# A recommendation tower on one core: four table lookups among the products in place of two

### Which function is being tuned?

```python
# B = 2048 samples, D = 128, 26 sparse features (tables of 1000 to 125000 rows), all float32
combined = concat([dense[:, None, :], tbl_0[ids[:, 0]], ..., tbl_25[ids[:, 25]]], axis=1)   # B x 27 x 128
z = einsum('bfd,bgd->bfg', combined, combined)            # the products of each sample's features
z = concat([dense, z[:, iu, ju]], axis=1)                 # 351 pairs above the diagonal
h = concat([z, dense], axis=1)
h = maximum(h @ W_top1 + b_top1, 0)                       # layer 1: 607 x 512
h = maximum(h @ W_top2 + b_top2, 0)                       # layer 2: 512 x 256
y = h @ W_top3                                            # result: 256 x 1
```

### What does the change do?

While chunk c's products are made, lookups 0 to 3 of chunk c+1 are done, where it was 0 and 1. Three of them fill the three Fps banks; the fourth uses the first bank of layer 1 (Lps), behind layer 1's last reader of it, and layer 1 of the next chunk waits until that lookup is evicted. The eight transpose groups follow lookups 4 to 9, two of these lookups with two groups each; chunk 0 keeps one group after each of lookups 2 to 9. Layer 2's first half moves ahead of the fifth piece of products, and the lookups stand behind pieces 4, 6, the result, and 7; in chunk 0 they stand behind pieces 2, 4, 6 and 7. ScalarE copies the dense feature after lookup 3 instead of first. The rest of the diff is bookkeeping of banks.

```diff
--- before.py
+++ after.py
@@ -39,20 +39,37 @@
 DENSE = U
 SLOTS = [s + 1 for s in LOOKUPS] + [0] + [s + 1 for s in GATHERED]
 
-
-TRANSPOSES_AFTER = {2: (0, 0), 3: (0, 1), 4: (0, 2), 5: (0, 3), 6: (1, 0), 7: (1, 1), 8: (1, 2), 9: (1, 3)}
-FILLS = []
-for _u in range(U):
-    FILLS.append(("lookup", _u))
-    if _u in TRANSPOSES_AFTER:
-        FILLS.append(TRANSPOSES_AFTER[_u])
-NF = len(FILLS)
 FBANKS = 3
 SPREADS = (U + 1) // 2
+
+
+
+AHEAD = 4
+AHEAD_IN_LAYER_BANK = 3
+
+
+FIRST_TRANSPOSES = {2: [(0, 0)], 3: [(0, 1)], 4: [(0, 2)], 5: [(0, 3)], 6: [(1, 0)], 7: [(1, 1)], 8: [(1, 2)], 9: [(1, 3)]}
+TRANSPOSES = {4: [(0, 0)], 5: [(0, 1), (0, 2)], 6: [(0, 3)], 7: [(1, 0), (1, 1)], 8: [(1, 2)], 9: [(1, 3)]}
+
+
+def transposes_after(c, u):
+    return (TRANSPOSES if c else FIRST_TRANSPOSES).get(u, [])
+
+
+
+FILLS = []
+for _c in range(CHUNKS):
+    _turn = 0
+    for _u in range(U):
+        for _fill in [("lookup", _u)] + transposes_after(_c, _u):
+            if _c and _fill == ("lookup", AHEAD_IN_LAYER_BANK):
+                FILLS.append((_c, _fill, "layer 1"))
+            else:
+                FILLS.append((_c, _fill, _turn % FBANKS))
+                _turn += 1
+PLACE = {(c, fill): i for i, (c, fill, bank) in enumerate(FILLS)}
+NF = len(FILLS) // CHUNKS
 assert NF == U + TILES * NT and NG == 4 * NT
-
-
-AHEAD = 2
 
 
 SQ = P // QUAD
@@ -195,8 +212,9 @@
         def group_index(c, h, t):
             return (c * TILES + h) * NT + t
 
-        def fill_bank(fill):
-            return FILLS.index(fill) % FBANKS
+        def fill_bank(c, fill):
+            bank = FILLS[PLACE[c, fill]][2]
+            return Lps[:, 0, :] if bank == "layer 1" else Fps[:, bank, :]
 
         def layer1_bank(c, n):
 
@@ -349,7 +367,7 @@
             def lookup_out(c, u):
                 fill = ("lookup", u)
                 act.wait_ge(looked_up, looked_up_by(c, u, HALVES - 1))
-                act.activation(features[:, :, u], Fps[:, fill_bank(fill), 0:CHUNK], ACT.Copy
+                act.activation(features[:, :, u], fill_bank(c, fill)[:, 0:CHUNK], ACT.Copy
                                ).then_inc(features_out, 1)
 
             def transpose_out(c, h, t):
@@ -357,7 +375,7 @@
                 slot = DENSE + 1 + TGROUPS[t][0]
                 act.wait_ge(transposed, transposed_by(c, h, t))
                 act.activation(features[:, h * P:(h + 1) * P, slot:slot + n],
-                               Fps[:, fill_bank((h, t)), 0:n * P].rearrange("d (f b) -> d b f", f=n),
+                               fill_bank(c, (h, t))[:, 0:n * P].rearrange("d (f b) -> d b f", f=n),
                                ACT.Copy).then_inc(features_out, 1)
 
             def dense_out(c):
@@ -432,19 +450,20 @@
                 if u + 2 < U:
                     table_hi(u + 2)
                 lookup_out(0, u)
-                if u in TRANSPOSES_AFTER:
-                    transpose_out(0, *TRANSPOSES_AFTER[u])
+                for group in transposes_after(0, u):
+                    transpose_out(0, *group)
             act.wait_ge(w1d_summed, 1)
             weights_hi(0, W1D[:, 0, :], wraw[:, 0:N1])
             for r in range(ROUNDS):
                 products_to_sbuf(0, r)
             act.wait_ge(small_landed, 16)
             for c in range(1, CHUNKS):
-                dense_out(c)
                 for u in range(U):
                     lookup_out(c, u)
-                    if u in TRANSPOSES_AFTER:
-                        transpose_out(c, *TRANSPOSES_AFTER[u])
+                    if u == AHEAD_IN_LAYER_BANK:
+                        dense_out(c)
+                    for group in transposes_after(c, u):
+                        transpose_out(c, *group)
                     if u == 4:
                         last_k_tile_back(c - 1, (0, 1))
                     if u == 5:
@@ -545,9 +564,9 @@
             weights_lo(0, W1D[:, 1, :], wraw[:, 0:N1], W1D[:, 0, :])
             one_hot(1, 1)
             for c in range(1, CHUNKS):
-                for u in range(AHEAD, U):
+                for u in range(ONEHOTS, U):
                     one_hot(c, u)
-                    if c == 1 and u == 4:
+                    if c == 1 and u == 5:
                         weights_lo(1, W1[:, 1, 0:2, :], wraw[0:KR, :].rearrange("p (k n) -> p k n", k=2),
                                    W1[:, 0, 0:2, :])
                     if c == 1 and u == 8:
@@ -576,12 +595,13 @@
         @block.tensor
         def _(pe):
             def wait_for_bank(c, fill):
-                i = FILLS.index(fill)
-                if i >= FBANKS:
-                    pe.wait_ge(features_out, c * NF + i - FBANKS + 1)
-                elif c:
-                    former = [n for n in range(NF) if n % FBANKS == i][-1]
-                    pe.wait_ge(features_out, (c - 1) * NF + former + 1)
+                i = PLACE[c, fill]
+                former = [n for n in range(i) if FILLS[n][2] == FILLS[i][2]]
+                if former:
+                    pe.wait_ge(features_out, former[-1] + 1)
+                if FILLS[i][2] == "layer 1" and c >= 2:
+
+                    pe.wait_ge(h1_out, (c - 2) * NB1 + 3)
 
             def look_up(c, u):
                 fill = ("lookup", u)
@@ -592,7 +612,7 @@
                     pe.wait_ge(onehot_ready, looked_up_by(c, u, half))
                     for k in range(half * KH, (half + 1) * KH):
                         for part in range(PARTS):
-                            last = pe.matmul(Fps[:, fill_bank(fill), 0:CHUNK], tbl[:, u, part, k, :],
+                            last = pe.matmul(fill_bank(c, fill)[:, 0:CHUNK], tbl[:, u, part, k, :],
                                              onehot[u % ONEHOTS][:, k, :],
                                              start=(k == 0 and part == 0), stop=(k == VK - 1 and part == PARTS - 1))
                     last.then_inc(looked_up, 1)
@@ -602,7 +622,7 @@
                 pe.wait_ge(x_landed[i % XGROUPS], 16 * 4 * (i // XGROUPS + 1))
                 wait_for_bank(c, (h, t))
                 for n, s in enumerate(TGROUPS[t]):
-                    last = pe.transpose(Fps[:, fill_bank((h, t)), n * P:(n + 1) * P], X[:, i % XGROUPS, n, :], ident[:, :])
+                    last = pe.transpose(fill_bank(c, (h, t))[:, n * P:(n + 1) * P], X[:, i % XGROUPS, n, :], ident[:, :])
                 last.then_inc(transposed, 1)
 
             def products(c, g):
@@ -666,8 +686,8 @@
 
             def feature_fills(c, u):
                 look_up(c, u)
-                if u in TRANSPOSES_AFTER:
-                    transpose_group(c, *TRANSPOSES_AFTER[u])
+                for group in transposes_after(c, u):
+                    transpose_group(c, *group)
 
             def spread_first_indices():
                 pe.wait_ge(ident16_ready, 1)
@@ -684,38 +704,42 @@
             pe.wait_ge(pad_zeroed, 1)
 
             pe.wait_ge(first_lidx_ready, FBANKS)
+            for u in range(U):
+                feature_fills(0, u)
+            products(0, 0)
             for u in range(AHEAD):
-                feature_fills(0, u)
-            for c in range(CHUNKS):
+                products(0, 2 * u + 1)
+                if u < AHEAD - 1:
+                    products(0, 2 * u + 2)
+                feature_fills(1, u)
+            for c in range(1, CHUNKS):
                 for u in range(AHEAD, U):
                     feature_fills(c, u)
-                if c == 0:
-                    for g in range(6):
-                        products(0, g)
-                    feature_fills(1, 0)
-                    products(0, 6)
-                    feature_fills(1, 1)
-                    products(0, 7)
-                    continue
                 if c == 1:
                     pe.wait_ge(w_lo, 4)
                     pe.wait_ge(small_landed, 16)
+
+                pe.wait_ge(features_out, PLACE[c, ("lookup", AHEAD_IN_LAYER_BANK)] + 1)
                 pe.wait_ge(xd_ready, c)
                 pe.wait_ge(xp_ready, c)
                 for n in range(NB1):
                     layer1(c - 1, n)
                     products(c, n)
+                layer2(c - 1, 0)
                 products(c, 4)
-                layer2(c - 1, 0)
+                if c < LAST:
+                    feature_fills(c + 1, 0)
                 products(c, 5)
                 layer2(c - 1, 1)
                 products(c, 6)
                 if c < LAST:
-                    feature_fills(c + 1, 0)
+                    feature_fills(c + 1, 1)
                 result(c - 1)
                 if c < LAST:
-                    feature_fills(c + 1, 1)
+                    feature_fills(c + 1, 2)
                 products(c, 7)
+                if c < LAST:
+                    feature_fills(c + 1, 3)
             pe.wait_ge(xd_ready, CHUNKS)
 
             pe.wait_ge(features_out, NF * CHUNKS)
```

### What does the profiler show before the change?

How to read it: one execution, slowest core, us unless ns; L and a number is a source line. 1 busy time by engine, 2 the same in 40 slices (tenths; PEclk the granted TensorE clock), 3 DMA queues, 4 the chain that set the end, 5 groups by cost and what they waited for, 6 DMA issues and landing times.

```text
span 378.3 us, 14291 instructions
## 1 busy us (share of the span) xinstructions
PE 336.0 (89%) x6250; PEld 310.8 (82%) x6250; DVE 246.2 (65%) x727; ACT 173.3 (46%) x293; POOL 252.5 (67%) x267
## 2 busy tenths in 40 slices
PE   3766559987999999999999999999999999999556
PEld 2766549986889998999989988999899998998454
DVE  5999835977359943897189835894389718942021
ACT  5756222643426553555345442655255534544304
POOL 5777777777777777777777777777777777700020
PEclk9999988996999999999999999999999999999969
DMA  7866542663226422553235322652255224500310
GB/s 201 229 172 179 172 111 52 214 193 77 63 62 208 133 65 67 198 126 80 73 137 157 112 72 56 211 138 56 68 197 133 78 69 140 145 9 3 142 38 0
DMA packets 35066, 43.85 MB, mean 116 GB/s; under 512 B 16935, under 2 KB 27065, under 8 KB 35005
## 3 DMA queue, kind: packets, MB, share of 16 engines
q1 hardware_dynamic: 22636, 25.07, 21.1%
q0 software_dynamic: 8320, 16.92, 18.1%
q10 hardware_dynamic: 4048, 0.97, 1.2%
HBM read 32.39 MB, written 10.53 MB: 113 GB/s over the span
## 4 chain that ended last, share of the span: by engine, by line
PE 72%; POOL 8%; DMA 6%; issue 6%; ACT 5%; SPq 2%; DVE 1%; ACTq 0%; DVEq 0%
PE Fps L595 30%; PE Gps L618 14%; PE Lps L638 9%; POOL X L329 8%; PE Fps L605 6%; PE Mps L651 5%; PE Lps L633 4%; SPq L233 2%; PE Mps L656 2%; PE Mps L663 2%; DMA Z<-late 2%; ACT XT L367 1%; DMA wraw<-in_w_pairs_dram 1%; DMA wraw<-in_w_dram 1%; ACT XT L352 1%
## 5 line engine op out<-in xcount | busy, mean ns | idle before, releaser
L329 POOL DMA_INDIRECT X<-in_tbl_dram,idx x256 | 249.2, 973 | 79.8 <-issue 77.1
L498 DVE TENSOR_SCALAR onehot<-lidx,rows 125x256 fp32r<-125x256 f16 x640 | 200.9, 387 | 55.1 <-PE Fps L595 53.4
L595 PE MATMUL Fps<-onehot,tbl 125*128 125x256 f32 x1280 | 176.4, 291 | 11.7 <-ACT XT L359 7.0
L595 PEld LDWEIGHTS Fps<-onehot,tbl 125*128 125x128 f32 x1280 | 161.1, 194 | 17.5 <-ACT XT L359 8.2
L352 ACT ACTIVATE XT<-Fps 128x256 f32<-128x256 f32 x80 | 53.4, 710 | 58.7 <-PE Fps L595 56.3
L618 PE MATMUL Gps<-XT 128*32 128x27 f32 x4096 | 55.5, 197 | 6.0 <-issue 4.7
L618 PEld LDWEIGHTS Gps<-XT 128*32 128x32 f32 x4096 | 46.7, 111 | 16.4 <-issue 6.5
L359 ACT ACTIVATE XT<-Fps 128x512 f32<-128x512 f32 x64 | 47.9, 748 | 5.8 <-PE Fps L605 5.8
L605 PE MATMUL Fps<-ident,X 128*128 128x128 f32 x256 | 39.4, 276 | 9.1 <-DMA X<-in_tbl_dram,idx 6.7
L638 PE MATMUL Lps<-XPR,W 117*128 117x256 f32 x270 | 39.3, 292 | 8.7 <-DVE XPR L572 8.7
L374 ACT ACTIVATE late<-Gps 128x432 f32<-128x432 f32 x32 | 30.3, 947 | 31.0 <-PE Gps L618 30.4
(11 more groups left out here) (44 smaller groups left out, 112.3 us busy)
## 6 DMA issues: line engine op xcount, KB each, us to landing
Z<-late SPq DMA_DIRECT2D x8, 864.0 KB, 3.6
late<-in_lookup_tables_dram SPq DMA_DIRECT2D x10, 448.0 KB
X<-in_tbl_dram,idx POOLq DMA_INDIRECT x256
Z<-late SPq DMA_DIRECT2D x8, 416.0 KB
lidx<-ids_dram SPq DMA_DIRECT2D x7, 384.0 KB, 4.5
lidx<-ids_dram SPq DMA_DIRECT2D x7, 256.0 KB, 3.4
late<-Z SPq DMA_DIRECT2D x60, 29.2 KB
D<-in_dense_dram SPq DMA_DIRECT2D x8, 128.0 KB
```

The source lines that it names most:

```text
L329: pool.indirect_dma_start(X[:, i % XGROUPS, n, :], None, a[f"tbl_{GATHERED[s]}"], bass.IndirectOffsetOnAxis(idx[:, c * TILES + h, s:s + 1], 0)
L498: last = dve.tensor_scalar(onehot[u % ONEHOTS][:, k, :], lidx[0:VP, u, :], rows[:, k:k + 1], None, ALU.is_equal)
L595: last = pe.matmul(Fps[:, fill_bank(fill), 0:CHUNK], tbl[:, u, part, k, :], onehot[u % ONEHOTS][:, k, :], start=(k == 0 and part == 0), st ...
```

### What were the times without the change?

| what | value |
|---|---|
| time, median of 3 runs | 382.29 us (381.52 to 384.1) |
| the profiled execution: its own time | 380.42 us |
| its span | 378.3 us |
| granted TensorE clock, share of full | 0.972 |
| TensorE busy (PE) | 336.0 us, 89% |
| GpSimd busy (POOL) | 252.5 us, 67% |
| VectorE busy (DVE) | 246.2 us, 65% |
| ScalarE busy (ACT) | 173.3 us, 46% |

### Faster or slower?

The kernel now needs 2.4% more time.

The changed kernel takes 391.82 us (median of 6 runs, 390.25 to 392.96) beside 382.12 us for the kernel before; the ratio is 1.0237, with a 95% interval from 1.0202 to 1.0272. It is slower. Runs more than 1.5% above the fastest of their kernel are left out of medians and ratios.

A forecast was written before the change was run, and what follows sets the result against it. The prediction took TensorE to bound the kernel from 89 us, gathers before. Added waits of 0.4 + 0.4 + 0.9 less gains of 0.6 and 0.1 made +1.0 us a chunk, +6 over chunks 2 to 7: 388.3 us, range 381.5 to 392.5.

The forecast's parts named there:

- The sum for a chunk: Per chunk, 0.4 + 0.4 + 0.9 - 0.6 - 0.1 = +1.0 us; chunks 2 to 7 make +6, so 388.3 us.
- the wait for Z: After lookup 4, ScalarE arrives before Z lands, delaying lookup 5's eviction and lookup 6: 0.4 to 1.4 us, say 0.9.
- the doubled transposes: Where two transpose groups follow a lookup, the next waits for its bank: 1.1 us against 0.71, 0.4 us twice a chunk.
- six waits: The +1.0 us a chunk counted once in each of chunks 2 to 7, +6 us in all.
- the theory that was first put to the test: Theory A: ScalarE's too-early wait for Z holds lookup 5's eviction; doubled groups behind lookups 8 and 9 leave 391 to 392 us.
- hole after the products removed: After a chunk's products, the first transposes' 0.34 us wait for ScalarE and slow first pair go: 0.6 us a chunk gained.
- products behind a lookup run faster: A piece of products behind a lookup takes 0.64 to 0.69 us instead of about 0.85: maybe 0.1 us a chunk gained.
- what chunks 0 and 1 gain is waited away: Before 89 us gathers bound the kernel; chunk 1's last transposes wait 2.54 us for one, so the new order gains nothing there.
- The limit by the gathers: If the added waits vanish, gathers, last issued at 329.6 for transposes at 336.4, allow some 4 us of gain: 378.3 us.

### Why the prediction came out right, with its largest wait too small

**The direction and the range.** It said 388.3 us, between 381.5 and 392.5, and slower by over 1% with a chance of 0.60. It was 391.82 us against 382.12. The sum for a chunk had the right terms: the wait for Z was taken too small and the doubled transposes too large. It had no term for the end of the kernel, where 3.4 of the 11.9 us between the two traces lie; and it counted six waits where five show in the chunks' lengths.

**The main cause.** ScalarE issues the DMAs that read the products (Z) back, and before the first of them it waits until Z has been stored. It does both in the order of its program, between two evictions. Since one more lookup is done before the products' end, and two of the transpose groups that stood ahead of this point now come behind it, ScalarE reaches it some 3 us earlier, before Z has landed; it stands, then issues two reads for 1.6 us, and only then evicts lookup 5. Lookup 6 was given the very bank of lookup 5, so TensorE stands too: 1.27 to 2.34 us in each of chunks 2 to 7, 9.6 us in all, and all the idle time listed for TensorE from 100 to 350 us. With nothing changed but the place of these reads, one lookup later, the kernel takes 381.66 us, ratio 0.9987 to the kernel before: all that the change had cost (9.7 us) comes back, and the mean chunk is 40.88 us again. In the old kernel, the reads moved two lookups forward make 398.06 us of 382, so the wait costs time without the change too.

**What was missing from the theory.** The early wait alone isn't the cause; the bank is its second half. With the doubled transposes moved behind the last two lookups, ScalarE still stood for Z, but lookup 6 had a free bank and the kernel took 383.03 us. The prediction had both halves in its sum (lookup 6 stands behind lookup 5's eviction), but the theory that was first put to the test counted only one, and expected no gain from that move.

**The terms, for a chunk.**

| term | predicted | measured |
|---|---|---|
| hole after the products removed | -0.6 us | gone; -0.6 |
| products behind a lookup run faster | -0.1 | -0.1 (chunk 3 from layer 1 to the products' end: 23.36 less a lookup of 2.1, against 21.38) |
| next lookup waits behind a doubled transpose group, twice | +0.8 | +0.5 (0.94 where two groups take 0.71) |
| wait for Z and two issues | +0.9 | +1.7 (1.60 idle on average, 0.1 more beside it) |
| sum | +1.0 | +1.5; the chunks grew by 1.57 (40.88 to 42.45) |

With the reads of Z one lookup later the mean chunk is back at 40.88 us; read that way the wait is worth all the 1.57 us and the other terms cancel.

The term that was most mis-sized is the wait for Z. The estimate was that its wrapped part lands 5.5 to 6.5 us after the products' end; it landed at 6.2 to 7.3. The stores were slower than in the kernel before: from the issue of the 864 KB store to the first read behind it, which waits for it, chunks 2 to 7 took 4.32 us on average, and 3.75 in the kernel before. Why isn't shown. ScalarE's first issue began 6.3 to 7.4 us after that end, so it was free at 8.1 us on average where the middle of the estimate was 7.6. That is 0.5 of the 0.8 us that the term is short; another 0.2 is that lookup 5's eviction was wanted at 6.5 us and not at 6.7 (lookup 5 ended 6.3 us after the products). The turn behind doubled transposes cost less than said, 0.23 us for 0.4: TensorE went on 0.04 us after the eviction (208.04 to 208.08), where 0.2 was assumed.

**The beginning.** That what chunks 0 and 1 gain is waited away held: layer 1 of chunk 1 starts at 89.74 us, 89.09 before. From there to chunk 2's layer 1 both kernels take 43.04 us, though the change has one of its six waits in it (1.55 us). The granted clock makes up for it: the same 780 matmuls keep TensorE busy for 42.63 us before and 41.41 in the change. It shows in the first 8 us, of before and of after (columns: window, its length, busy time of each engine, granted clock, DMA share, GB/s):

```profile
...
89.09:97.00 7.91, 7.91 (x160) 7.42 (x161) 5.49 (x18) 3.06 (x6) 6.08 (x7) 0.68 0.22 55
...
```

```profile
...
89.74:97.60 7.86, 7.81 (x230) 6.98 (x231) 5.58 (x19) 3.53 (x8) 6.03 (x7) 1.00 0.23 57
...
```

Before, TensorE had waited 2.54 us for a gather just ahead and ran at a mean of 0.68 of the full clock; in the change it had waited 1.80 us and ran at the full 2.4 GHz. That this hid one wait was luck; the prediction didn't count on it. So five waits show in the chunks' lengths, 7.9 us, 0.6 stand at the beginning and 3.4 at the end, together the 11.9 us between the spans. The limit by the gathers is there too: with the reads one lookup later and the doubled transposes behind the last two lookups as well (380.77 us), TensorE's waits of 0.51 to 1.20 us are for gathered rows.

**The end**, on which the sum was silent, is 3.4 us longer in the profiled execution. The stretches of the last chunk, before and then after (columns as above):

```profile
...
336.53:354.88 18.35, 17.44 (x601) 15.76 (x600) 2.34 (x6) 9.10 (x17) 0.00 (x0) 1.00 0.02 5
354.88:358.38 3.50, 0.44 (x4) 0.23 (x2) 0.00 (x0) 0.00 (x0) 0.00 (x0) 1.00 0.78 321
...
363.99:378.30 14.31, 10.88 (x64) 9.14 (x64) 3.05 (x8) 4.24 (x11) 0.00 (x0) 0.86 0.00 0
...
```

```profile
...
345.04:364.42 19.38, 17.49 (x601) 15.84 (x600) 2.33 (x6) 9.11 (x17) 0.00 (x0) 1.00 0.02 3
364.42:369.00 4.58, 0.44 (x4) 0.23 (x2) 0.00 (x0) 0.00 (x0) 0.00 (x0) 0.82 0.71 287
...
374.75:390.20 15.45, 12.07 (x64) 10.46 (x64) 3.05 (x8) 4.24 (x11) 0.00 (x0) 0.80 0.00 0
...
```

1.0 us lies in a gap among the products (1.65 us against 0.67), 1.1 in Z's last store, 1.1 in the last layers, where the granted clock was 0.80 against 0.86. Putting back the old order of layer 2 and the products there gave 391.62 us, no difference that can be told. So these 3.4 us are seen, and their cause isn't shown. In part they don't hang on the wait for Z: the kernel with the reads one lookup later, level with the one before, still has 43.75 us there against 41.8.

**How the trace tells it.** A queue that stands for a semaphore before it issues a DMA leaves no row: the row begins at 205.75, when Z has landed. That is what the Trainium skill says (Perfetto Trace Analysis, "DMA Instruction — HWDGE (DVE, Sync)"): the profiler counts an issue from the moment its semaphores are satisfied. The section adds that the mechanism is the same whichever engine issues. This trace agrees: the eviction behind it is shown as 3.60 us of "issue" before 207.35, of which the two issues are 1.56. The chain of waits names the cause, the store to Z that landed at 205.65.

### What carries over to other kernels?

When work is moved ahead of a point in one engine's program, ask of every other engine what it now reaches earlier in its own program, and look up when that is ready: a DMA issue with a wait in front, put between evictions, is harmless only as long as it is reached after its data. Such an issue has a window, not only an earliest place; here one lookup earlier cost 10 us (391.82 for 381.66) and one lookup later about as much (391.24). And when buffers are few, see which one the delayed release holds: the same delay cost 2.5 us of idle time instead of 9.6 when the next lookup took another bank.

### What did the runs show of the hardware?

- An issue of a DMA costs ScalarE its time: 0.76 to 0.96 us each, 0.77 as a rule, four in a chunk. The eviction behind a pair of them began 0.04 us after they ended (207.31 to 207.35), while one that stands ahead of an issue can still run beside it (203.50 and 203.60 us in the kernel with the reads one lookup later). The Trainium skill (DMA: Bandwidth & Descriptors, "Issuing engines are not separate DMA queues") calls the sequencer's time for an issue usually small beside the DMA. The trace of one run agrees: with the reads two lookups later, a read of 29 KB was issued in 0.76 us and landed after 4.60. For an engine that evicts banks the 0.76 us count all the same.
- The same store of 416 KB, issued from the same queue, took 4.50 to 5.76 us to land in chunks 2 to 7 of the changed kernel, and its issue 0.44 to 2.18 us. Why isn't shown.
- A short wait of TensorE was followed by a lower clock in one run and not in another. With the reads after lookups 6 and 7, the mean granted clock was 0.93 in the stretch behind a wait of 2.30 us at 177.18, which took 24.46 us where the same work in chunk 2 took 23.96 at the full clock of 2.4 GHz. In the changed kernel lookup 6's wait of 2.34 us was followed by the full clock (1.00 from 208.08 to 232.00 us), so the length of the wait alone doesn't decide it (columns as above):

```profile
...
133.42:157.38 23.96, 23.90 (x636) 21.14 (x637) 13.52 (x43) 7.33 (x14) 18.17 (x20) 1.00 0.23 60
...
177.18:201.64 24.46, 24.46 (x636) 21.96 (x637) 13.71 (x43) 7.26 (x14) 18.67 (x20) 0.93 0.25 61
...
```
